# A decoder on one core: fillers of even steps placed behind the second turn of a group

## The edit

In the loop of TensorE the call that issues the filler of an even step is moved behind the two calls that issue the turn of step s-2. The other engines' orders, the tables and the work stay as they are.

```diff
                     pair_scores(seg, s + 1)
-                    fill(seg, s)
                     if had:
                         pair_turn(seg, s - 2, 0)
                         pair_turn(seg, s - 2, 1)
+                    fill(seg, s)
                     if attended:
                         output(seg, s - 6)
                         output(seg, s - 5)
```

## What the kernel has to compute

```python
def _mha(s, t, kv_w, q_w, o_w, o_b, mask):
    kv = s @ kv_w
    k, v = jnp.split(kv, 2, axis=-1)
    q = t @ q_w
    k, v, q = (_heads(k), _heads(v), _heads(q))
    scores = jnp.einsum('bhqd,bhkd->bhqk', q, k) * D ** (-0.5)
    scores = jnp.where(mask[:, None] == 0, jnp.float32(-1000000000.0), scores)
    attn = jax.nn.softmax(scores, axis=-1)
    o = jnp.einsum('bhqk,bhkd->bhqd', attn, v)
    o = o.transpose(0, 2, 1, 3).reshape(t.shape[0], t.shape[1], H * D)
    return o @ o_w + o_b

def step(t, p):
    skv, sq, sow, sob, ckv, cq, cow, cob, w1, b1, w2, b2, pg, pb = p
    tn = _ln(t, norm_g, norm_b)
    t = _mha(tn, tn, skv, sq, sow, sob, tgt_mask) + t
    tn = _ln(t, norm_g, norm_b)
    t = _mha(src, tn, ckv, cq, cow, cob, src_mask) + t
    tn = _ln(t, pg, pb)
    t = t + (jax.nn.relu(tn @ w1 + b1) @ w2 + b2)
    return (t, None)
```

## Where the time went without the edit

| what | value |
|---|---|
| median of 3 runs | 1655.93 us (1654.83 to 1659.97) |
| the profiled execution | 1656.45 us, span 1654.7 us |
| TensorE busy | 1597.0 us, 97% |
| VectorE busy | 1301.9 us, 79% |
| ScalarE busy | 1303.9 us, 79% |
| GpSimd busy | 1006.5 us, 61% |
| chain of waits, share of TensorE | 90% |
| idle of TensorE before turns (L567) | 22.8 us, of it 10.5 after VectorE's copy and 9.4 with no releaser shown ("issue") |

### One profiled run, no edit

The page is one execution under the profiler, slowest core; times in us unless marked ns, Lnnn a source line. Parts: engine busy times, 40 slices in busy tenths (PEclk is TensorE's granted clock), DMA queues, the critical chain, the costliest instruction groups (busy, mean ns, idle before and its releaser), DMA issues.

```text
span 1654.7 us, 51843 instructions
## 1 busy us (share of the span) xinstructions
PE 1597.0 (97%) x18680; PEld 1308.3 (79%) x18680; DVE 1301.9 (79%) x4873; ACT 1303.9 (79%) x4157; POOL 1006.5 (61%) x2083
## 2 busy tenths in 40 slices
PE   5999999999999999999999999999999999999987
PEld 4788778888778887788887878888777888888765
DVE  6887887888788788878878787888788788876745
ACT  4778888778887777888877888777888877788854
POOL 4566775556776546776556776556677555555533
PEclk8999999999999999999999999999999999999998
DMA  7100200010200010020010020001020000000000
GB/s 186 51 2 2 54 2 2 2 56 2 55 2 2 2 56 2 2 54 2 2 41 17 2 54 2 2 2 56 2 54 2 2 2 18 2 2 2 2 1 13
DMA packets 53772, 33.96 MB, mean 21 GB/s; under 512 B 21648, under 2 KB 50192, under 8 KB 53520
## 3 DMA queue, kind: packets, MB, share of 16 engines
q1 hardware_dynamic: 53520, 30.64, 7.0%
HBM read 30.11 MB, written 0.52 MB: 19 GB/s over the span
## 4 chain that ended last, share of the span: by engine, by line
PE 90%; DVE 6%; issue 1%; ACT 1%; DMA 1%; SPq 0%; POOL 0%; POOLq 0%; ACTq 0%
PE att L589 21%; PE scores L517 18%; PE turned L567 12%; PE out_ps L609 12%; PE turned L546 12%; PE scores L633 2%; DVE scores L1007 2%; PE att L633 2%; PE scores L662 2%; PE att L624 1%; PE att L657 1%; DVE probsT L1022 1%; PE scores L657 1%; PE att L662 1%; PE att L642 1%
## 5 line engine op out<-in xcount | busy, mean ns | idle before, releaser
L1321 POOL TENSOR_SCALAR probs<-probs,row_inv 128x256 f32<-128x256 f32 x1536 | 712.0, 483 | 349.4 <-DVE row_inv L1017 348.4
L845 ACT ACTIVATE probs<-scores,min_u 128x256 f32<-128x256 f32 x1536 | 711.4, 479 | 17.4 <-DVE min_u L1007 16.9
L1007 DVE CUSTOM_DVE_ANT_0 scores<-scores,neg_cross 128x256 f32<-128x256 f32 x768 | 306.8, 441 | 98.6 <-PE scores L517 98.6
L1007 DVE CUSTOM_DVE_ANT_0 scores<-scores,neg_self 128x256 f32<-128x256 f32 x768 | 306.8, 441 | 47.8 <-PE scores L517 47.8
L853 ACT ACTIVATE probsT<-turned 128x512 f32<-128x512 f32 x384 | 230.6, 601 | 123.7 <-PE turned L567 119.7
L845 ACT ACTIVATION_READ_ACCUMULATOR probs<-scores,min_u 128x1 f32 x1536 | 327.3, 213 | 0.0
L1022 DVE COPY probsT<-turned 128x512 f32<-128x512 f32 x384 | 264.4, 688 | 64.1 <-PE turned L567 62.7
L567 PE MATMUL turned<-ident,probs 64*128 64x64 f32 x6144 | 266.7, 226 | 22.8 <-DVE probsT L1022 10.5
L567 PEld LDWEIGHTS turned<-ident,probs 64*128 64x128 f32 x6144 | 233.1, 139 | 63.8 <-issue 55.5
L864 ACT ACTIVATE q_hi<-turned 128x1024 fp32r<-128x1024 f32 (+1 forms) x190 | 153.9, 810 | 127.3 <-PE turned L546 127.3
L1007 DVE DVE_READ_ACCUMULATOR2_ANT min_u<- 128x1 f32 x1536 | 217.0, 141 | 0.0
(11 more groups left out here) (234 smaller groups left out, 3291.1 us busy)
## 6 DMA issues: line engine op xcount, KB each, us to landing
w_qkv<-in_sa_kv SPq DMA_DIRECT2D x12, 512.0 KB, 6.7
w_qkv<-in_sa_q SPq DMA_DIRECT2D x6, 512.0 KB, 4.9
w_o<-in_sa_ow SPq DMA_DIRECT2D x6, 512.0 KB, 4.1
cw<-in_ca_qT SPq DMA_DIRECT2D x6, 512.0 KB, 6.2
cw<-in_ca_ow SPq DMA_DIRECT2D x6, 512.0 KB, 7.1
cw<-in_ca_kvT SPq DMA_DIRECT2D x24, 128.0 KB, 4.7
w_up<-in_ff_w SPq DMA_DIRECT2D x6, 256.0 KB, 2.9
w_down<-in_ff_w SPq DMA_DIRECT2D x6, 256.0 KB, 3.2
```

Of the source, the lines that this page charges most:

```text
L845: e = nc.scalar.activation(probs[:, slot, r, :], scores[:, score_bank(s, j), r, :], ACT.Exp, bias=min_u[:, slot, r:r + 1], scale=-1.0, acc ...
L1007: d = nc.vector.tensor_tensor_reduce(out=scores[:, score_bank(s, j), r, :], in0=scores[:, score_bank(s, j), r, :], in1=neg_cross[:, b, :] ...
L1321: g = nc.gpsimd.tensor_scalar(probs[:, slot, r, :], probs[:, slot, r, :], row_inv[:, slot, r:r + 1], 1.0, ALU.mult, ALU.mult)
```

## Timing with the edit

New time over old: 1.0382, so slower.

The changed kernel takes 1720.14 us (median of 4 runs, 1719.23 to 1720.25) against 1655.86 us for the kernel before on the same chip: the ratio is 1.0382, 95% interval 1.0369 to 1.0395. That is 64 us slower. The profiled execution took 1720.25 us, its span is 1718.4 us, 63.7 us longer than the span before.

What follows compares the result with a forecast made beforehand. The prediction took TensorE to bound the kernel. Moved fillers at 60 us, ScalarE's order at up to 5 us more and GpSimd's catching up at about 7 us less summed to +58 us: 1714 us, range 1692 to 1736.

Steps and rivals of the forecast that it cites:

- TensorE sets the pace, and the even fillers are free where they stand: TensorE's loop: busy 1597.0 of 1654.7 us; a norm filler before the second turn is free, standing in time otherwise spent waiting.
- The second turn would start 1.25 us after the second scores in every filled group: TensorE, filled groups: the turn starts about 1.25 us after the second scores, and the filler then comes whole.
- Each filler then costs 0.38 us, 60 us for 157: TensorE, 157 moved fillers: 0.38 us each, 60 us together, if VectorE's schedule is unchanged.
- forecast at 0.35 us more: TensorE, mlp_up filler behind the second turn: adds about 0.9 us against 0.54 in front, so 0.35 us more.
- ScalarE, which takes the filler ahead of the turn, costs up to 5 us: ScalarE, fillers it takes before the turn's second half: copy, exps and perhaps a query start later, up to 5 us.
- Longer groups let GpSimd catch up and give 7 us back: GpSimd: longer groups let it catch up and remove some turn waits, a gain of about 7 us.
- no wait behind the turn would repay the loss: TensorE behind the second turn: outputs and queries hardly wait now, so nothing there repays the loss.

Runs made afterwards that it cites:

- both edits: Changed kernel with one output put in front of the second turn and ScalarE's half of the turn put ahead of the filler: 1704.33 us, ratio 1.0287.

## Afterwards

### Why the prediction was right in its direction, and wrong in its terms

The main cause of the 64 us is that fillers had stood in a wait that the change leaves empty: TensorE waits for VectorE's copy of a group's first turn (the transposes of the probabilities) before it can start the second, and its idle time in front of turns rose from 22.8 to 84.0 us with the same busy time. Around that, two later effects of the same move, ScalarE's order and the late norms, make up more than half of the loss.

- *TensorE sets the pace, and the even fillers are free where they stand.* Right. Groups without a filler kept their time to 0.01 us on average. Two spare transposes, put in front of the second turn of the 34 groups without a filler in the kernel before, changed its time by a ratio of 1.0006 (0.9996 to 1.0015).
- *The second turn would start 1.25 us after the second scores in every filled group.* Right for 112 of 151 filled groups. Nearly all the others come right behind the statistics of a norm, where VectorE's copy is later. At steps 14, 38 and 46 the second turn starts at 1.46 to 1.77 us and at step 30 at 1.77, but the copy had ended as late before; at step 30 a filler that filled 1.98 us had hidden it. At steps 62 and 70 the start moved by 0.45 us, to 1.70, and at step 54 to 2.90.
- *Each filler then costs 0.38 us, 60 us for 157.* This is the step that failed, by size. The prediction took what a norm showed in front of the turn, 0.37 us. Behind the turn it takes 0.28 us, and the outputs behind it need 0.10 us less to the first query. An mlp_up (half of the MLP's first product), forecast at 0.35 us more, cost 0.16. Measured are 0.18 us a group on average, 23 us for 130 groups, and the same spare piece, 0.13 to 0.17 us dearer behind than in front, agrees.
- *ScalarE, which takes the filler ahead of the turn, costs up to 5 us.* Too small. First query to first value grew by 17 us, as the second query of a group waits for ScalarE's half of the copy. With only ScalarE's order turned round the changed kernel took 1704.94 us, 15 us less: 12 us came off in that stretch and 3 at step 54, where the clock fell less often.
- *Longer groups let GpSimd catch up and give 7 us back.* Wrong in sign here. The catching up is there, but it is outweighed: in front of step 54 the group is 0.38 us longer, while GpSimd starts to split the norm filler's rows 0.80 us later. The root behind it, VectorE's normalising and its copy then come later, and the second turn of the next group with them. At step 54 TensorE then stood idle for 1.95 us, its granted clock fell from 1.00 to 0.50, and the group grew from 8.32 to 11.00 us in all five layers: 13.4 us, where the prediction had 5 times 0.38. With that one filler back in front the group took 8.71 us and the kernel 1705.76 us. At steps 62 and 70 the trace shows the same chain, later by 0.37 to 0.65 us at the root, but no run took it away.

So the direction was reasoned rightly, and the size was luck: the 58 us forecast lay near the 64 us measured because a term put at 60 us was in truth about 23, and some 40 us came from effects held to be small or of the other sign. The forecast that no wait behind the turn would repay the loss held; only the 0.10 us of the outputs came back.

### What to carry to other kernels

In a tuned order each piece may be hiding a particular wait, so before one is moved, ask what it hides where it is and what it would hide where it goes; price it by what it takes in the new place, not by what it showed in the old. An engine with a fixed order that takes the moved piece must have its order moved too, or it idles for a piece not yet issued with ready work behind it. A wait can cost more than itself: behind some of the waits of about 2 us here TensorE came out at half its clock.

### What the runs showed of the hardware

- The granted clock fell to 0.50 behind 1.95 us of TensorE idle in five groups of five, but behind 2.20 us in only two of five (with ScalarE's order turned round) and behind 1.80 us in one of five (with both edits). With a filler ahead of the wait and 1.03 us idle left it never fell. Waits of nearly one length thus cost 9.7 or 11.3 us a group; why the clock falls behind one and not behind another stays open.
- A small piece costs more when it stands alone: one output of four products took 0.64 us between other work, two outputs in a row 0.91 us. A norm filler took 0.37 us in front of a turn and 0.28 us behind it. The 0.10 us of the outputs is one interval: their second product starts 0.22 us after the first right behind a turn, and 0.11 us after it behind a filler, like all later ones.
